# Two layers of cross-attention and feed-forward on one core: queries that travel by halves, two input buffers, and a new order of work on every engine

**Profile.** One profiled execution on the slowest core, in us unless ns is written; L12 is line 12 of the kernel. 1 busy time (PEld: TensorE's weight loads), 2 busy tenths in 40 slices (PEclk: granted clock), 3 DMA queues, 4 the chain that ended last, 5 costly groups with the idle time before them and its releaser, 6 DMA issues.

```text
span 272.4 us, 5602 instructions
## 1 busy us (share of the span) xinstructions
PE 251.5 (92%) x2053; PEld 172.1 (63%) x2053; DVE 198.7 (73%) x529; ACT 172.0 (63%) x323; POOL 78.0 (29%) x94
## 2 busy tenths in 40 slices
PE   8999999898999899979998999889999998899894
PEld 6645666534776577536785776456865776577584
DVE  2539678966676899986768899975878988714473
ACT  1666752684966748887757768878657581573530
POOL 8049812105356021108632211055450220001000
PEclk9999999977999999999999999999999999999999
DMA  5500165250000490260003800630005314300001
GB/s 142 241 0 0 49 188 86 109 124 0 2 4 0 129 193 2 113 136 24 2 1 116 192 13 2 196 74 2 4 35 149 51 60 122 89 4 2 0 0 39
DMA packets 15258, 18.36 MB, mean 67 GB/s; under 512 B 1152, under 2 KB 9344, under 8 KB 15232
## 3 DMA queue, kind: packets, MB, share of 16 engines
q1 hardware_dynamic: 15232, 18.02, 25.0%
HBM read 10.67 MB, written 7.34 MB: 66 GB/s over the span
## 4 chain that ended last, share of the span: by engine, by line
PE 54%; issue 15%; DVE 14%; ACT 10%; POOL 3%; DMA 2%; SPq 0%; POOLq 0%; ACTq 0%
PE psA L1413 5%; PE psD L1593 4%; PE psO L1689 4%; PE psA L1369 3%; PE psA L1423 3%; PE psO L1435 2%; DVE E L967 2%; PE psD L1352 2%; PE psC L1640 2%; ACT lnx L551 2%; ACT Qm L577 2%; PE psA L1357 2%; DMA ctx<-in_ctx 2%; DVE hrec L964 2%; PE psA L1448 2%
## 5 line engine op out<-in xcount | busy, mean ns | idle before, releaser
L483 POOL TENSOR_TENSOR hs<-E 128x512 f32<-128x512 f32 x16 | 21.9, 1367 | 61.3 <-ACT E L593 61.3
L1352 PE MATMUL psD<-onesr 128*128 128x512 f32 x97 | 31.8, 452 | 1.0 <-POOL onesr L443 1.0
L956 DVE TENSOR_REDUCE negM<-psA 128x128 fp32r<-128x1024 f32 x14 | 17.1, 1224 | 16.4 <-PE psA L1413 14.7
L463 POOL TENSOR_TENSOR lnrs<-lnve,nhalf 128x2 f32<-128x2 f32 x16 | 11.7, 733 | 55.0 <-DVE lnve L922 55.0
L704 ACT ACTIVATE E<-psC 128x1024 f32<-128x1024 f32 x16 | 16.5, 1028 | 15.1 <-PE psC L1577 14.9
L1352 PEld LDWEIGHTS psD<-onesr 128*128 128x128 f32 x97 | 18.7, 207 | 6.8 <-issue 2.9
L1689 PE MATMUL psO<-pack,hid 128*128 128x128 f32 x160 | 21.3, 277 | 0.0
L1689 PEld LDWEIGHTS psO<-pack,hid 128*128 128x128 f32 x160 | 20.0, 191 | 1.5 <-DVE hid L1138 0.7
L967 DVE TENSOR_TENSOR E<-E,hrec 128x1024 f32<-128x1024 f32 x16 | 19.8, 1240 | 0.5
L1413 PE MATMUL psA<-Qm,Kg 64*128 64x512 f32 x56 | 16.3, 660 | 3.2 <-ACT Kg L571 2.2
L1036 DVE TENSOR_REDUCE negM<-psC 128x8 f32<-128x1024 f32 x14 | 17.0, 1218 | 2.8 <-PE psC L1539 2.8
(11 more groups left out here) (232 smaller groups left out, 637.7 us busy)
## 6 DMA issues: line engine op xcount, KB each, us to landing
KS<-k_stack SPq DMA_DIRECT2D x8, 384.0 KB, 5.9
QS<-q_stack SPq DMA_DIRECT2D x12, 192.0 KB
k_stack<-Kh SPq DMA_DIRECT2D x8, 256.0 KB, 2.9
q_stack<-Qh SPq DMA_DIRECT2D x6, 256.0 KB, 2.3
xin<-in_x SPq DMA_DIRECT2D x4, 256.0 KB, 4.5
ctx<-in_ctx SPq DMA_DIRECT2D x4, 256.0 KB, 4.2
k_stack<-Kl SPq DMA_DIRECT2D x4, 256.0 KB, 2.2
out<-y SPq DMA_DIRECT2D x4, 256.0 KB, 4.2
```

The source lines that it names most:

```text
L483: p.tensor_tensor(hs[:, 0:4], e[:, 0:4], e[:, 4:8], ALU.add).then_inc(hs_step, 1)
L956: v.tensor_reduce(negM0[:], scores0(g, b)[:, :].rearrange("p (h q) -> p q h", h=H0), AX.X, ALU.max, negate=True).then_inc(m0_ready, 1)
L1352: t.matmul(ps, onesr[:], onesr[:].unsqueeze(1).to_broadcast([128, 4, 128]), start=True, stop=True)
```

**Timings so far.**

- time, median of 3: 271.58 us
- the profiled execution: 274.32 us, span 272.4 us
- TensorE busy: 251.5 us (92%)
- VectorE busy: 198.7 us (73%)
- ScalarE busy: 172.0 us (63%)
- GpSimd busy: 78.0 us (29%)
- repeated products (`spin`, L1352): 97, 31.8 us busy
- DMA: 18.36 MB, 25.0% of 16 engines

**Task.**

```python
x = x + L0_xattn(layernorm(x), ctx)            # 8 heads of 16, softmax over the heads (axis=1), not the keys
x = x + L0_ffn(layernorm(x))                   # rows and rhs rounded to 127 steps, product 128x128, scaled back
x = x + L1_xattn(layernorm(x), ctx, mask)      # 16 heads of 8, biases, softmax over the keys
x = x + L1_ffn(layernorm(x))                   # router, top 6 of 8 experts (width 64) and a shared one (width 128)
```

**Change tried.** Queries: every group's queries now go to DRAM and back in two halves, where before only the last group's did; the second half of group g's is produced and read back in the stage that follows. `xin` has two buffers, and the next group's input is loaded, normalized and turned ahead of the next stage. `MX` has two buffers. The lists of all five engines are reordered, and `both` has no repeated products any more; the head and the last stage have theirs placed anew.

```diff
-        xin, ctx = sb("xin", [128, GB, D]), sb("ctx", [128, GB, D])
+        xin, ctx = [sb(f"xin{i}", [128, GB, D]) for i in range(2)], sb("ctx", [128, GB, D])
...
-        MX = sb("MX", [128, 2, S], F32R)
+        MX = [sb(f"MX{i}", [128, 2, S], F32R) for i in range(2)]
...
+        def turned(m, b):
+            return MX[(m + b) % 2 if m == NG - 1 else m % 2]
...
             def load_x(g):
-                if g > 0:
+                if g > 1:
                     for h in range(2):
-                        sp.wait_ge(full[f"A{h}"], upto(g - 1, f"O0p{h}"))
-                sp.dma_start(xin[:], ...).then_inc(s_x, 16)
+                        sp.wait_ge(full[f"A{h}"], upto(g - 2, f"O0p{h}"))
+                sp.dma_start(xin[g % 2][:], ...).then_inc(s_x[g % 2], 16)
...
+            def queries_in(g, h):
+                sp.wait_ge(q_stacked[h], 48 * g + 48)
+                if g == 0:
+                    sp.wait_ge(zero_q, 1)
+                for v in (4 * h + 2, 4 * h + 3):
+                    wait(sp, full[bank_of(max(g - 1, 0), f"s{v}")], prev(g, f"s{v}"))
+                cols = half_cols(h)
+                src = q_stack.rearrange("(w j r) t -> j r w t", w=4, j=4)
+                for j in range(4):
+                    row = 64 * (j // 2) + 24 * (j % 2)
+                    sp.dma_start(QS1[row:row + 24, :, j % 2, cols].bitcast(F32), src[j][:, :, cols]).then_inc(qs1_dma[h], 16)
...
             def both(g):                                   # SyncE
                 m = g - 1
+                if has_next(g):
+                    load_x(g + 1)
+                queries_in(m, 1)
                 keys_lo(g)
+                if has_next(g):
+                    load_ctx(g + 1)
                 keys_hi(g)
                 keys_in(g)
...
-                queries_lo(g)
-                queries_hi(g)
-                queries_in(g)
+                queries_hi(g, 0)
+                queries_lo(g, 0)
+                queries_in(g, 0)
+                queries_hi(g, 1)
+                queries_lo(g, 1)
                 store(m)
...
             def both(g):                                   # ScalarE, first and last part
                 m = g - 1
-                a1_ln(g)
-                a3_q1_low(m, 1)
-                a1_t(g)
                 a1_tc(g)
                 a1_q(g)
                 a1_k(g)
-                a1_diag(g)
-                a1_fill(g)
                 a2_exp(g, 0)
...
+                a3_q1_low(g, 0)
+                if has_next(g):
+                    a1_ln(g + 1)
                 normalize_half(2, x2, g, 1)
-                a3_q1_low(g, 0)
                 a3_t2(g, 1)
+                a3_q1(g, 1)
+                if has_next(g):
+                    a1_t(g + 1)
+                a3_q1_low(g, 1)
                 warm_exp()
-                a3_q1(g, 1)
...
             def both(g):                                   # VectorE, first part
...
                 b_max(m, 6)
+                b_max(m, 7)
                 a2_max(g, 0)
-                b_max(m, 7)
-                a3_sums(m)
                 b_mx(m)
                 a2_max(g, 1)
                 a2_norm(g, 0)
+                if has_next(g):
+                    a1_stats(g + 1)
                 a2_max(g, 2)
...
-                if v == 4 and m == NG - 1:
-                    pe.wait_ge(qs1_late, 64)
+                if v % 4 == 0:
+                    pe.wait_ge(qs1_dma[v // 4], 64 * m + 64)
...
             def stage_a(g):                                # TensorE, last part
...
-                spin(11)
                 a3_qT(g, 1)
                 spin(2)
                 a3_qmm(g, 1)
+                a3_q1(g, 0)
+                spin(3)
+                a3_q1_split(g, 0)
+                b_scores(g, 0)
+                b_scores(g, 1)
                 spin(8)
-                a3_t2(g, 0)
-                spin(2)
-                a3_q1(g, 0)
-                spin(2)
-                b_scores(g, 0)
                 a3_t2(g, 1)
-                b_scores(g, 1)
-                a3_q1_split(g, 0)
-                a3_q1(g, 1)
-                spin(2)
-                a3_q1_split(g, 1)
...
             def both(g):                                   # TensorE
                 m = g - 1
+                a1_t(g)
+                a3_q1(m, 1)
                 b_scores(m, 2)
-                a1_t(g)
                 b_scores(m, 3)
-                a1_tc(g)
+                a3_q1_split(m, 1)
                 a1_q(g)
                 b_scores(m, 4)
-                a1_k(g)
+                a1_tc(g)
                 b_scores(m, 5)
                 b_scores(m, 6)
+                a1_k(g)
+                b_scores(m, 7)
                 a2_scores(g, 0)
                 a1_v(g)
-                b_scores(m, 7)
+                b_turn(m)
                 a2_bias(g, 0)
-                b_turn(m)
...
-                spin(2, "T3", m)
                 c2_t(m)
                 a3_v1(g)
                 c2_router(m)
-                spin(1, "lgT", m)
                 c2_lgT(m)
...
             def stage_c(m):                                # TensorE
+                a3_q1(m, 1)
                 spin(3, "AV01", m)
+                a3_q1_split(m, 1)
                 b_turn(m, 0)
                 b_scores(m, 2)
                 b_scores(m, 3)
                 spin(7, "AV01", m)
+                c1_scores(m, 0)
                 b_turn(m, 1)
                 b_scores(m, 4)
-                c1_scores(m, 0)
                 c1_scores(m, 1)
```

More of the change, by code:

```diff
@@ L88 @@
     "D": ["AV01", "AV23", "WtT", "W0", "W3"],
-    "O": ["MT0", "MT1", "MT2", "MT3"],
+    "O": ["MT1", "MT2", "MT3"],
 }
@@ L237, in build @@
         s_pack = [sem(f"s_pack{i}") for i in range(4)]
-        s_mask, s_x, s_ctx, s_mk, s_out = sem("s_mask"), sem("s_x"), sem("s_ctx"), sem("s_mk"), sem("s_out")
+        s_mask, s_ctx, s_mk, s_out = sem("s_mask"), sem("s_ctx"), sem("s_mk"), sem("s_out")
+        s_x = [sem(f"s_x{i}") for i in range(2)]
         zero_v, zero_r, zero_q = sem("zero_v"), sem("zero_r"), sem("zero_q")
@@ L250, in build @@
         k1_split, q1_split = sem("k1_split"), sem("q1_split")
-        k_written, q_written, ks1_dma = sem("k_written"), sem("q_written"), sem("ks1_dma")
-        qs1_dma, qs1_late = sem("qs1_dma"), sem("qs1_late")
+        k_written, ks1_dma = sem("k_written"), sem("ks1_dma")
+        qs1_dma = [sem(f"qs1_dma{h}") for h in range(2)]
         q_stacked = [sem(f"q_stacked{h}") for h in range(2)]
@@ L324, in keys_in, with queries_hi @@
                     sp.dma_start(KS1[64 * h:64 * h + 48].bitcast(F32), src[h]).then_inc(ks1_dma, 16)
-            def queries_hi_half(g, h):
-                if g < NG - 1:
-                    return
+            def queries_hi(g, h):
                 sp.wait_ge(qh1_ready, nth(g, h))
-                wait(sp, qs1_dma, 64 * g)
+                wait(sp, qs1_dma[h], 64 * g)
                 cols = half_cols(h)
@@ L403, in stage_a @@
                 load_pack(2)
-                keys_lo(g)
                 load_ctx(g + 1)
                 keys_hi(g)
+                keys_lo(g)
+                queries_lo(g, 0)
+                queries_hi(g, 0)
                 keys_in(g)
-                load_x(g + 1)
-                queries_hi(g)
-                queries_lo(g)
-                queries_in(g)
+                queries_in(g, 0)
+                queries_lo(g, 1)
+                queries_hi(g, 1)
             def both(g):
                 m = g - 1
+                if has_next(g):
+                    load_x(g + 1)
+                queries_in(m, 1)
                 keys_lo(g)
+                if has_next(g):
+                    load_ctx(g + 1)
                 keys_hi(g)
                 keys_in(g)
[L418 to L430, removed]
+                queries_hi(g, 0)
+                queries_lo(g, 0)
+                queries_in(g, 0)
+                queries_hi(g, 1)
+                queries_lo(g, 1)
                 store(m)
             def stage_c(m):
+                queries_in(m, 1)
                 store(m)
@@ L467, in rstd @@
                     pool.wait_ge(cst["ones"], 1)
+                if i == 0:
+                    wait(pool, ln[0]["out"], g)
+                    wait(pool, ln[0]["out2"], min(g, 1))
                 pool.wait_ge(ln[i]["var"], g + 1)
@@ L497, in stage_a @@
                 rstd(0, g)
+                rstd(0, g + 1)
+                zero_rows()
                 fills(g)
@@ L515, in both @@
                 headsum(g, 1)
+                fills(g)
                 headsum(g, 2)
-                fills(g)
+                if has_next(g):
+                    rstd(0, g + 1)
                 headsum(g, 3)
@@ L520, in both @@
                 rstd_half(1, g, 0)
+                rstd_half(1, g, 1)
+                rstd_half(2, g, 0)
             def stage_c(m):
-                rstd_half(1, m, 1)
-                rstd_half(2, m, 0)
                 bias_residual(m)
@@ L549, in normalize @@
                 act.wait_ge(ln[i]["shift"], g + 1)
```

(193 more changed lines are left out.)

91 lines of the change are left out of this document (39 added, 52 removed).

**Estimate beforehand.** TensorE was taken to bound the kernel nearly everywhere, with chains of waits in the head and last group. Terms of 1.5 + 2 + 1.5 + 1 + 0.5 = 6.5 us off 271.6 gave 265.1 us, range 259.5 to 271.

**After the run.** Run time went up by 1.6%.

The changed kernel took 276.74 us, the median of four executions (275.52 to 277.46), the kernel before 272.24 us beside it (271.44 to 273.28): a ratio of 1.0159, with a 95% interval of 1.0103 to 1.0214. Executions more than 1.5% above the fastest of their kernel are left out of the ratios; the table of executions further down has all of them.

The account below looks back on a forecast made before the run.

Parts of the forecast that it names:

- The waits for the next group's input where two stages meet: Seams of the three middle stages: waits of 0.71 and 0.48 us go with two input buffers, 1.5 us gained.
- The slow clock of the first middle stage: First middle stage, 59.75 us against its twin's 57.11: about 2 of 2.6 us of slow clock go with the seam waits.
- The head: Head: the second half of the queries leaves for the next stage and normalization no longer closes it, 1.5 us gained.
- The repeated products taken out of the middle stages: Middle stages: products cost 0.62 us for two, mostly covering a wait that stays; 0.3 us a stage, 1 us in all.
- The last group: Last group, 45.90 us: earlier first half of queries and two buffers for turned maxima, VectorE's queue unchanged; 0.5 us gained.
- The way named for the other side: Middle stages: without repeated products the clock drops, three drops of 2.6 us, ending at 273 us; slower by over 1%: 0.12.

**Why the prediction was wrong.**

Forecast were 265 us, in a range of 259.5 to 271, with 6.5 us gained in five places. Measured were 276.74 us against 272.24, a ratio of 1.0159 (interval 1.0103 to 1.0214): slower.

**The main cause.** The lasting loss is 1.5 us, at the start of the head. The second input buffer lets group 1's input be loaded at once, and VectorE's list was changed to take its statistics before the mask's columns. VectorE works its list in order, stood 2.66 us for that load, and TensorE, which needs the columns to count the mask, stood 1.51 us; the first scores started at 15.62 us instead of 14.20. With those statistics moved behind the first maximum, and with them the GpSimd and VectorE steps that use them, the scores started at 13.87 us, the kernel took 273.54 us against 273.37 of the kernel before on the same chip (ratio 0.9980, interval 0.9942 to 1.0019), and its span at full clock (by a straight line of span against mean granted clock through all 127 executions) was 269.5 us instead of 271.4, beside 270.0 of the kernel before. The rival is the seven repeated products that TensorE issues between that count and the scores. They cost nothing without the wait, as the kernel that had it taken out kept all seven. Behind the wait they take 1.71 us of the chain that ended last, so they help to turn it into a late start; with three of them and the wait left, the span at full clock was still 271.2 us, but there TensorE's clock fell to 0.56 at the scores, so what the products take of the loss behind the wait is not shown. That VectorE's queue lets nothing overtake is also what the Trainium skill states in "PSUM — Partial Sum Buffer", section "Engine vs sequencer instructions" (VectorE's queue is a strict FIFO); the trace agrees, with the columns' copy at 13.41 us, 2.6 us later than in the kernel before, although its own input was there at 10.14.

**The rest of the 4.5 us is which executions were compared.** Both kernels' times go in steps with the granted clock: the kernel before has a mean span of 269.8 us at a mean clock of 1.000 (12 executions), 271.2 at 0.991 to 0.994 (25), 274.8 at 0.975 (6). The four executions of the changed kernel had 0.988, 0.987, 0.987 and 0.975; the four of the kernel before took 271.44 to 273.28 us, times that among its later executions belong to a clock of 0.993 or more (theirs is not recorded). Over all executions with a recorded clock the means are 275.83 us (16) and 274.21 (70), 1.6 us or 0.6% apart: about 1.5 us for the wait, and the remainder within what the clock scatters.

Step by step:

- *The waits for the next group's input where two stages meet, 1.5 us (1.7 in the trace of the kernel before).* Right that they would go: this group's input is turned without a wait at 111.89 us, where the kernel before waited 0.48 us. Wrong that this gains: two whole periods, from one group's router output to the next one's, take 57.33 and 57.13 us, before 57.14 and 57.05. TensorE stands elsewhere, 4.31 us of the first period instead of 3.82. Which chain sets the 57 us was not tried.
- *The slow clock of the first middle stage, 2 us.* This step failed. The stage's 59.75 us against its twin's 57.11 was read as a property of the stage, from one execution; in another of the same kernel it ran at 1.00 throughout and ended 2.7 us earlier (89.15 instead of 91.86 us).
- *The head, 1.5 us gained because the second half of the queries leaves its end.* This step failed worst: the kernel lost 1.5 us there. It looked at what leaves the head's end and not at what enters its beginning. With the wait taken out, the first group's router output came 0.46 us earlier than in the kernel before at full clock; that is what the rest of the change was worth there in that execution. The head's new order is worth more than that: with the head's old order put back beside the rest of the change, the span at full clock was 270.7 us, 1.2 us longer than with the new order and its wait taken out (269.5), and 0.7 us longer than the kernel before (270.0). So the rest of the change costs some of what the new order gains; which part of it does was not tried.
- *The repeated products taken out of the middle stages, 0.3 us a stage.* Mis-sized: nothing was gained. Without them TensorE waits 0.48 us more for the late layers' input and 0.67 instead of 0.44 us for the router's output; that they only covered these waits is read from the trace, as they were not put back alone.
- *The last group, 0.5 us.* From the third group's router output to the last one's took 48.94 us, before 48.88, and the rest of the span 17.4, before 17.5: nothing.
- *The way named for the other side,* that the clock drops in the middle stages without the products. In the changed kernel's first profile the later two middle stages ran at 1.00. Over all executions the mean clock is 0.9866 for the changed kernel, 0.9892 before, and 0.9872 and 0.9903 for the two kernels with the statistics moved (three products ahead of the first scores, and seven), which lack the products too. It is not the cause of the loss; a small share, 0.5 us by the first two means, can be neither shown nor excluded.

What is left of the rework is worth nothing that these runs can measure in time: the changed kernel without its wait is level with the kernel before (ratio 0.9980, interval 0.9942 to 1.0019). By the line it is 0.4 us shorter, with a standard error of 0.2 on the difference.

**What to carry to other kernels.**

An input that is loaded earlier still has a consumer, and that consumer stands in an engine's in-order list: read, for each instruction that was moved forward, when its input lands and who waits for the instruction behind it. Where TensorE's clock comes and goes, compare executions at an equal mean clock before explaining a difference of one per cent, and don't read a gain from one execution's slow stretch. Products that fill a wait gave back nothing here when they were taken out, as what the wait is for came no sooner; the same products behind a wait stand in the way.

**What was not expected of the hardware.**

- The same middle stage at the same time of the span kept the full clock in one execution and lost it in another. Busy time by windows in the second middle stage, first of the changed kernel with its statistics moved and three products ahead of the first scores, then of the same with seven (the middle stages are the same):

```profile
114.00:116.00 2.00, 1.19 (x5) 0.51 (x6) 2.00 (x2) 1.43 (x3) 0.00 (x0) 1.00 0.53 160
116.00:118.00 2.00, 1.90 (x13) 1.03 (x9) 1.37 (x3) 0.00 (x0) 0.00 (x0) 1.00 0.00 1
```

```profile
114.00:116.00 2.00, 1.19 (x5) 0.59 (x6) 2.00 (x2) 1.35 (x3) 0.00 (x0) 0.92 0.53 139
116.00:118.00 2.00, 2.00 (x7) 0.63 (x4) 0.56 (x2) 0.00 (x0) 0.00 (x0) 0.50 0.00 0
```

- An operation of VectorE took four times as long while GpSimd worked: at 32.78 us of the changed kernel (its instructions in order of time, VectorE's and then GpSimd's) a normalization of 128x128 took 1.40 us, where the same line took 0.34 us at 44.67 us. GpSimd's sum over heads ran from 32.81 to 34.10:

```profile
32.78 1.40 DVE L928 TENSOR_SCALAR lnx<-x,lnmv,lnrs 128x128 f32<-128x128 f32 x1
...
44.67 0.34 DVE L928 TENSOR_SCALAR lnx<-x,lnmv,lnrs 128x128 f32<-128x128 f32 x1
```

```profile
32.81 1.29 POOL L462 TENSOR_TENSOR hs<-E 128x512 f32<-128x512 f32 x1
```

  It came back, with 1.41 us, in the other two profiles that keep the wait in the head, and in neither of the two with the statistics moved, where no instruction of that line took over 0.35 us. It stands in the chain that ended last of the changed kernel, so some of the 1.5 us that the wait costs may come about by it; that GpSimd is its cause, and what it costs, no run shows.
